# Input pieces of 1 MB stored as two 512 KB blocks with 4,096-byte rows

### Which function is being tuned?

```python
def fake_quant(x, scale, zp):
    q = jnp.clip(jnp.round(x / s + z), 0.0, 255.0)
    return (q - z) * s
...
# per core: x is 128 x 1024, ctx is 1024 x 1024; FF = 3584
x = x + tanh(g_xattn[0]) * matmul(fake_quant(layernorm(x)), fake_quant(ctx_4096))
...
gate_out = y @ (gate_t * gate_s[:, None]).T      # y = layernorm(x)
up_out   = y @ (up_t * up_s[:, None]).T
hidden   = silu(gate_out) * up_out
x = x + tanh(g_ffn[0]) * (hidden @ (down_t * down_s[:, None]).T)
```

### What was edited?

In HBM each 1 MB piece (and the 768 KB pieces of the second column block) was [128 partitions, whole row]: 8,192 contiguous bytes for each partition (6,144 for 768 KB). Now it is [2 blocks, 128 partitions, half row]. The half rows land in the same places of the same staging slots, so what the compute engines read is the same. Each piece is still one DMA. The pieces of the last column block, x, down_s and the outputs keep their layout.

```diff
     def piece_source(p):
         if p < FT:
-            return gate_up[p]
+            return gate_up[p].rearrange("a p n -> p a n")
         b, j, first, tiles = DOWN[p - FT]
         width = DOWN_BLOCKS[b][1]
+        if in_halves(p):
+            return down[b][j].rearrange("a p n -> p a n")
         return down[b][j][:, first * width:(first + tiles) * width]
+
+    def in_halves(p):
+        return p < FT or DOWN[p - FT][0] < len(DOWN_BLOCKS) - 1
...
             for s in range(CTX_SLOTS):
-                sp.dma_start(stage[:, s, :].bitcast(F32), ctx_in[s]).then_inc(ctx_arrived[s], 16)
+                sp.dma_start(ctx_stage[:, 2 * s:2 * s + 2, :],
+                             ctx_in[s].rearrange("a p n -> p a n")).then_inc(ctx_arrived[s], 16)
...
-                sp.dma_start(stage[:, slot, 0:piece_words(p)], piece_source(p)).then_inc(piece_in[p], 16)
+                landing = stage[:, slot, 0:piece_words(p)]
+                if in_halves(p):
+                    landing = landing.rearrange("p (a n) -> p a n", a=2)
+                sp.dma_start(landing, piece_source(p)).then_inc(piece_in[p], 16)
...
-        return cols.reshape(FT // nf, nf, P, width).transpose(0, 2, 1, 3).reshape(FT // nf, P, nf * width)
+        if first + width == H:
+            return cols.reshape(FT // nf, nf, P, width).transpose(0, 2, 1, 3).reshape(FT // nf, P, nf * width)
+        return cols.reshape(FT // nf, 2, nf // 2, P, width).transpose(0, 1, 3, 2, 4).reshape(
+            FT // nf, 2, P, nf // 2 * width)
...
-        "gate_up": np.concatenate([by_tile(gate_t), by_tile(up_t)], axis=2).reshape(FT, P, 2 * KT * P),
+        "gate_up": np.concatenate([by_tile(gate_t), by_tile(up_t)], axis=2)
+                          .reshape(FT, P, 2, KT * P).transpose(0, 2, 1, 3),
...
-        return c.reshape(KT // 2, 2, P, H).transpose(0, 2, 1, 3).reshape(KT // 2, P, 2 * H)
+        return c.reshape(KT // 2, 2, P, H)
```

### What did one profiled run look like?

The page is one execution under the profiler, slowest core; times in us unless marked ns, Lnnn a source line. Parts: engine busy times, 40 slices in busy tenths (PEclk is TensorE's granted clock), DMA queues, the critical chain, the costliest instruction groups (busy, mean ns, idle before and its releaser), DMA issues.

```text
span 156.0 us, 2008 instructions; the slowest of 8 cores (153.4 to 156.0 us)
## 1 busy us (share of the span) xinstructions
PE 93.7 (60%) x673; PEld 62.6 (40%) x673; DVE 88.3 (57%) x203; ACT 78.9 (51%) x113; POOL 5.0 (3%) x12
## 2 busy tenths in 40 slices
PE   0000399207999998756567555575666567567663
PEld 0000234005688886544355434463422122223343
DVE  0485899789779957637465365553853413321261
ACT  3056998428057856635454355544744524232451
POOL 2000020000000000000000000000000000300020
PEclk9999999975599999999999999999999999999999
DMA  3999999999999999999999999999999999999960
GB/s 110 249 292 313 345 347 342 321 321 357 332 336 361 330 334 347 332 344 351 330 344 317 328 357 311 307 321 361 321 365 334 342 364 338 334 354 304 324 229 23
DMA packets 8075, 49.44 MB, mean 317 GB/s; under 512 B 897, under 2 KB 1409, under 8 KB 3074
## 3 DMA queue, kind: packets, MB, share of 16 engines
q1 hardware_dynamic: 8066, 49.32, 94.6%
HBM read 48.80 MB, written 0.52 MB: 316 GB/s over the span
## 4 chain that ended last, share of the span: by engine, by line
DMA 69%; PE 16%; DVE 5%; ACT 5%; issue 3%; SPq 1%; DVEq 0%
DMA stage<-in_gate_up 32%; DMA stage<-in_down 29%; DMA stage<-in_ctx 8%; PE ps L291 6%; PE ps L262 6%; ACT w L339 3%; PE ps L314 2%; PE ps L272 1%; DVE x_row L569 1%; DVE stats L422 1%; ACT a_q L354 1%; ACT aT L359 1%; DVE w L467 1%; PE ps L251 1%; ACT y_parts L375 0%
## 5 line engine op out<-in xcount | busy, mean ns | idle before, releaser
L339 ACT CAST w<-stage 128x1024 f16<-128x1024 int32 (+6 forms) x48 | 44.7, 936 | 46.3 <-DMA stage<-in_down 23.4
L291 PE MATMUL ps<-xT,w 128*128 128x256 f16 x448 | 54.5, 281 | 20.5 <-ACT w L339 19.7
L467 DVE CAST w<-stage 128x1024 f16<-128x1024 int32 (+6 forms) x48 | 30.4, 636 | 50.3 <-DMA stage<-in_down 25.7
L291 PEld LDWEIGHTS ps<-xT,w 128*128 128x128 f16 x448 | 43.8, 101 | 31.1 <-issue 12.8
L314 PE MATMUL ps<-w,hid 128*128 128x512 f16 (+1 forms) x112 | 23.6, 354 | 13.1 <-ACT w L339 13.1
L314 PEld LDWEIGHTS ps<-w,hid 128*128 128x128 f16 x112 | 9.8, 98 | 26.8 <-ACT w L339 18.2
L394 ACT ACTIVATE silu<-gate,gs_eff 128x128 f32<-128x128 f32 x28 | 9.7, 393 | 7.6 <-DVE gate L480 7.5
L323 ACT ACTIVATE stage<-stage,x_row,der 128x1024 f32<-128x1024 f32 x8 | 9.5, 1233 | 5.0 <-DMA stage<-in_ctx 5.0
L251 PE MATMUL ps<-ident,a_q 128*128 128x128 f16 x8 | 1.0, 305 | 17.0 <-ACT a_q L354 17.0
L480 DVE TENSOR_REDUCE gate<-ps 128x256 f32<-128x512 f32 x14 | 9.6, 685 | 1.4 <-PE ps L291 1.4
L480 DVE TENSOR_REDUCE up<-ps 128x256 f32<-128x512 f32 x14 | 9.6, 684 | 0.9 <-PE ps L291 0.6
(11 more groups left out here) (69 smaller groups left out, 41.0 us busy)
## 6 DMA issues: line engine op xcount, KB each, us to landing
stage<-in_gate_up SPq DMA_DIRECT2D x28, 1024.0 KB, 24.2
stage<-in_down SPq DMA_DIRECT2D x7, 1024.0 KB, 26.4
stage<-in_down SPq DMA_DIRECT2D x7, 768.0 KB, 23.6
stage<-in_ctx SPq DMA_DIRECT2D x4, 1024.0 KB, 13.8
stage<-in_down SPq DMA_DIRECT2D x2, 384.0 KB, 19.3
x_row<-in_x SPq DMA_DIRECT2D x1, 543.5 KB, 5.0
stage<-in_down SPq DMA_DIRECT2D x1, 512.0 KB, 19.1
stage<-in_down SPq DMA_DIRECT2D x1, 256.0 KB, 15.5
```

The costliest lines, as they stand in the source:

```text
L291: mm = pe.matmul(ps[:, bank + a, j * 2 * P:(j + 1) * 2 * P], weights[:, a, k, :], xT[:, k, :, :].rearrange("p m c -> p (m c)"), start=(k = ...
L339: nc.scalar.copy(w16[:, p % RING, 0:half], stage[:, (p + CTX_SLOTS) % STAGE, 0:half]).then_inc(act_cast, 1)
L467: V.tensor_copy(w16[:, p % RING, half:words], stage[:, (p + CTX_SLOTS) % STAGE, half:words]).then_inc(dve_cast, 1)
```

### What were the times without the change?

| What | Value |
|---|---|
| Time, median of 3 runs | 157.81 us (157.32 to 159.28) |
| The profiled execution's own time | 157.82 us |
| Its span (slowest core) | 156.0 us |
| Spans of the eight cores | 153.4 to 156.0 us |
| Granted TensorE clock, mean by core | 0.945 to 0.967 |
| DMA packets, bytes | 8,075, 49.44 MB |
| Mean rate over the span | 317 GB/s |
| PE, DVE, ACT busy | 93.7, 88.3, 78.9 us |

### Faster or slower?

Run time went up by 2.4%.

The changed kernel takes 161.7 us (median of 6 runs, 160.57 to 162.67), against 157.88 us for the kernel before in the same comparison: a ratio of 1.024 (95% interval 1.020 to 1.028). The change costs 3.8 us; the lower end of the interval is 1.0199, so whether it costs more than 2% is not quite settled.

A forecast was written before the change was run, and what follows sets the result against it. The prediction took the one input queue to bound the kernel, with memory probably setting its rate. From 157.8 us it took 1.0 us for better-spread reads, giving 156.8 us, range 152.5 to 159.5.

The forecast's parts named there:

- the one input queue bounds the kernel: Input DMA: engines full from 15 to 145 us at 330 to 340 GB/s, chain of waits 69% DMA.
- a common limit of memory, behind which packets are free: Input reads: eight cores agreeing closely suggests memory, not packet cost, sets the rate; then nothing moves.
- two blocks read in turn, or shorter packets, may spread the reads better: Input reads: each 1% of rate is worth 1.4 us; two thirds of a per cent counted, -1.0 us.
- The slices at 357 to 365 GB/s: Stretches of the profile before, beside others at 301 to 321 GB/s, taken to leave room for a better rate.
- The time given for a mean rate of 350 GB/s: Input reads: a mean of 350 GB/s would give a kernel time of 152.9 us.
- The way to the other side: DMA engines: unhidden 20 ns per packet, times 368, 7.4 us, giving 165.2 us; slower by over 2% had chance 0.11.
- issuing is no limit: Input queue's own engine: 48 issues at 0.33 us, with several pieces standing in the queue, so issue does not limit.

### Why was the prediction wrong?

The forecast was 156.8 us, with a range of 152.5 to 159.5; the changed kernel took 161.7 us, against 157.88 us before.

**That the one input queue bounds the kernel** was right. The DMA share of the chain of waits rose from 69 to 75% as the kernel slowed. The clock of TensorE did not set the time: in a kernel with whole rows in two blocks, a core with a mean granted clock of 0.81 had a span of 154.9 us, when the slowest core of that execution, at 0.956, had 156.7 us.

**That eight cores at 338 to 340 GB/s mean a common limit of memory, behind which packets are free,** was the step that failed. Equal rates also follow when 16 equal engines on each core work through equal packets. The packet records of the kernel before spoke against it: 65% of the packets of 8,192 bytes took the commonest time, 309 ns, to within 3 ns, the mean was 390.5 ns, and the shorter packets of the same trace (159 ns for 4,096 bytes, 84 ns for 2,048) lie on a line with 9 ns at zero length. That packets which two times in three meet no delay leave no slack for further ones was an argument; the runs then showed it.

The main cause of the outcome is this fixed time of each packet, 9 ns, paid 368 times more on each engine: 368 x 9 ns = 3.3 us of the 3.8 us lost. Three measurements show it. The mean rate of the eight cores between 50 and 140 us fell from 338.8 to 330.1 GB/s, which over 46.4 MB is 3.6 us. The same short packets without the two blocks took 161.84 us against 157.87, while the two blocks with whole rows took 158.37 us. And packets a quarter as long took 170.46 us, at 314 to 318 GB/s, where 4 x 84 - 309 = 27 ns for each 8,192 bytes give 9.9 of the 12.6 us. What the packets take beyond their commonest time stayed at 78 to 82 ns for 8,192 bytes in all of these, so it did not shrink enough to hide the fixed time.

The Trainium skill, "DMA: Bandwidth & Descriptors", section "Where 436 GB/s comes from", derives a ceiling of 435 GB/s for the 16 ports through which a core's 16 engines reach its on-chip memory; the traces agree, since the 150 ns by which 4,096 further bytes lengthen a packet are 27.3 GB/s for one engine and 437 for 16. The same page, section "Why small descriptors are slow (HBM only)", puts a fixed overhead of about 3 cycles on each packet, beside one cycle for every 32 bytes, and calls the joining of consecutive descriptors worthwhile only at 256 bytes or less. The traces agree that a fixed part exists, but not in its size: with 150 ns for the 128 cycles of 4,096 bytes, 3 cycles are 3.5 ns, an estimate from that page, and the fixed part is 9 ns. Joining descriptors is not the same as longer rows, and no run here did it; rows of 8,192 bytes in place of 4,096 were worth 2.4% of the time.

**That two blocks read in turn, or shorter packets, may spread the reads better, worth -1.0 us,** found nothing. Whole rows in two blocks took 158.37 us against 157.87 us (ratio 1.003, 1.000 to 1.006): no gain, perhaps 0.5 us of loss. The slices at 357 to 365 GB/s were no sign of room: the changed kernel has slices of 360 too, at a lower mean. The time given for a mean rate of 350 GB/s, 152.9 us, should have been 153.1 us (46.4 MB at 350 in place of 338 GB/s); nothing hung on it.

**The way to the other side,** a fixed cost of a packet that is not hidden, was what happened, at less than half the assumed size: 20 ns and 7.4 us were assumed, 9 ns are in the trace. Priced from the packet durations, it would have given 157.8 + 3.3 = 161.1 us, against 161.7 measured.

**That issuing is no limit** (48 issues of 0.33 us) had a number that did not hold: SyncE is held 2.86 us in an issue after the change. No run shows that this costs the changed kernel time. Its DMA engines stayed full (share 1.00), its chain of waits has 1% for the issue, as before, and with the old packets and two pieces fewer in the queue the kernel took 157.85 us, as before. That last run left the issue itself at 0.33 us, so a held issue was not tested by itself; with rows of 2,048 bytes it has 7% of the chain, and may have a part there.

What stays open: some 0.5 us of the 3.8, and about 3 us of the 12.6 with rows of 2,048 bytes. They go roughly with a wider distance between the first and the last engine of a piece (3.1 us before, 3.7 after, 5.4 with rows of 2,048 bytes), but short rows read in sequence lay 4.3 us apart and took no longer (161.84 us). The cause was not isolated; nor is it known what the 80 ns of waiting in 8,192 bytes are.

### What carries over to other kernels?

Where the DMA engines are full, price a layout by its packets before talking of memory: count them for each engine, and take the fixed part from the commonest durations of two lengths in the trace (here 2 x 159 - 309 = 9 ns). A busy share of 1.00 and equal rates on all cores do not say that memory is the limit; the share of packets at their commonest duration is better evidence. Between 2,048 and 8,192 bytes, the lengths tried here, longer contiguous rows in HBM were faster, and neither the order nor the spacing of the rows repaid shorter ones.

### What did the runs show of the hardware?

- A packet between 2,048 and 8,192 bytes took 9 ns and 0.0366 ns for each byte when nothing delayed it (84, 159, 309 ns), and these 9 ns added to the time on a chip where all eight cores read at over 300 GB/s each.
- The delay on top went with the bytes, not with the packets: 81.5, 79.4 and 78.1 ns for 8,192 bytes, read in packets of 8,192, 4,096 and 2,048.
- An issue of 1 MB by SyncE took 0.33 us with rows of 8,192 bytes, but a median of 2.9 us with rows of 4,096 (256 packets instead of 128) and 3.2 us with rows of 2,048, with the DMA engines full all the while. That SyncE waits for room in a queue would be an inference, and a queue that holds a fixed number of packets does not come out of the landings: 23.4 us from issue to landing at 3.2 us a piece are an estimated 7.4 pieces or 1,900 packets of 4,096 bytes, 18.4 us at 3.3 us a piece 5.6 pieces or 2,800 packets of 2,048.
- The 16 engines' shares of one DMA landed 3.1 us apart on average, first to last, in the kernel before, and 5.4 us apart with packets of 2,048 bytes. Two pieces fewer in the queue left that at 3.0 us.
